# ScalarE takes the magnitudes and scaled values of the last pair of groups, and the third tiles are stored in other portions

## The chip, the cores and the metric

The kernel runs on one core of a Trainium2 chip. The metric is device time in microseconds (us) of one execution, as the median of several. Five engines share the core's on-chip memory: TensorE (PE, matrix products; PEld is its weight load), VectorE (DVE), ScalarE (ACT), GpSimd (POOL), and SyncE (SP), which in this kernel does nothing but issue transfers. Engines run their own instruction streams and meet only at semaphores. Transfers to and from the chip's main memory are issued by SP (and a few by ACT) and carried out by 16 DMA engines; in the profile they are queue q1 (issued by SP) and q10 (issued by ACT).

## The reference, cut to what matters

The input is 32 sequences of 750 frames with 8 channels. Patches of 16 frames at a stride of 8 give 92 tokens of 128 values for each sequence, 2944 tokens in all.

```
h = patches @ W + b                                # [32, 92, 128]
h = h + attention(layernorm(h))                    # gated attention, squared relu scores
y = layernorm(h)
x_scale = 448 / max|y|   over all tokens           # one number for the whole tensor
w_scale = 448 / max|weight|
q  = fp8_e4m3(clip(y * x_scale))                   # rounded to 8-bit floating point
wq = fp8_e4m3(clip(weight.T * w_scale))
h = h + (q @ wq.T) / (x_scale * w_scale)           # float32 result, [32, 92, 128]
```

What matters for the change is the last part: since `x_scale` needs the maximum over all tokens, none of the rounding to 8 bits can begin before the attention of all tokens is done.

## The kernel before, in words

The 32 sequences are handled as 8 groups of 4 (G = 8); a group has T = 4 x 92 = 368 tokens, laid out as three tiles of 128 rows, of which the third begins at token 240 and so repeats 16 rows of the second. Two neighbouring groups make a pair (PAIRS = 4). A software pipeline over the groups, with the order of every engine written out by hand in `step`, does projection, attention and the second layernorm; it leaves the normalised rows transposed in `yT` (128 x 2944, one column per token) and the residual `h2` (128 rows, three tiles of 128 columns per group).

After that comes the end phase, which the change touches. Its order is written out engine by engine.

VectorE reduces the maximum (lines 1129 to 1144) and from it makes `xmag`, the scale and its relatives. The rounding to 8 bits is done by a trick on float32 numbers: a "coarse" value that holds the exponent of y is added to y scaled, which drops the bits that don't fit, and is subtracted again. There are two ways in the kernel to get there:

- Way one, for pairs 0 and 3. ScalarE makes |y| in bf16 (`magnitudes`, line 644, one instruction per group, before the scale is known). VectorE makes `coarse` from it (`coarser`, line 1146), then `summed` = y * scale + coarse (`sums`, line 1152), then `yq` = summed - coarse (`differences`, line 1158).
- Way two, for pairs 1 and 2. ScalarE makes coarse and scaled values in two instructions over the whole pair of 736 columns (`magnitude_and_scaled`, line 733: lines 738 and 739). VectorE has two instructions left: `summed` = max(coarse, least) - scaled (line 1172) and `yq` = max(coarse, least) - summed (line 1176).

VectorE does pair 0, 1, 2, 3 in this order. The last pair goes in pieces: sums of its first group, differences of its first group, sums of its second group, and the differences of the second group in columns 0 to 255 and 256 to 367. The semaphore `yq_ready` counts the pieces.

TensorE (lines 572 to 585) goes through the groups n = 0 to 7, three products of a tile each with `wout`, into a bank of its own for each group, in which the residual stands already (`residual`). After the products of group n it raises `ffn_ready`. The third tile of group 7 goes into bank 0 again, as the last product of all.

ScalarE (lines 741 to 751) does `magnitude_and_scaled(1)`, then `wout`, then `magnitude_and_scaled(2)`, then, in the order of n, the copy of each bank back to `h2` (line 749, which raises `out_ready`); the last copy of group 7 has two tiles only, its third is copied by VectorE (line 1185, `last_ready`). Then ScalarE issues the store of group 7's first two tiles itself (line 751).

SP (lines 307 to 316) waits for `out_ready` of group n and issues `store_tiles(n)`, the first two tiles of a group (256 rows of 512 bytes, 128 KB), for n = 0 to 6. The third tiles, of which only the last 112 rows are stored, go in portions over several groups (`store_ends(lo, hi)`, 56 KB per group): groups 0 to 3 behind n = 3, groups 4 and 5 behind n = 5, groups 6 and 7 at the end, behind `last_ready`. SP works this list strictly in order. The kernel ends when all eleven stores have reported.

Of the kernel before, what the change touches and what calls it, by code (L numbers as in the profile page):

```python
# [32 lines left out]
G = SEQS // GB  # L33
PAIRS = G // 2
T = GB * S
# [20 lines left out]
def build(nc, patches, tok_w, uv_t, uv_b, o_t, ffn_w, cols, rows, bias_t, consts, out):  # L56
    ctx = ExitStack()
    with ctx:
# [87 lines left out]
        def sems(*names):  # L146
            return [sem(name) for name in names]
# [33 lines left out]
        yabs_ready, split_coarse, scaled_ready, coarse_ready, sum_done, yq_ready = sems("yabs_ready", "split_coarse", "scaled_ready", "coarse_ready", "sum_done", "yq_ready")  # L181
# [31 lines left out]
        def wait(eng, s, value):  # L213

            if not isinstance(value, int) or value > 0:
                eng.wait_ge(s, value)
# [10 lines left out]
        def steps(eng, step, to=G):  # L227

            for k in range(FIRST, to + 1):
                step(Group(0, k))  # L230
# [24 lines left out]
        def store_tiles(eng, n):  # L255

            rows_of = h2[:, bass.ts(n, NT * D)].rearrange("p (j d) -> p j d", j=NT)
            eng.dma_start(out[n * T:n * T + 256, :].rearrange("(j p) d -> p j d", p=128),
                          rows_of[:, 0:2, :]).then_inc(out_done, 16)

        def store_ends(eng, lo, hi):

            rows_of = h2[:, lo * NT * D:hi * NT * D].rearrange("p (g j d) -> p g j d", g=hi - lo, j=NT)
            to = out[lo * T:hi * T, :].rearrange("(g t) d -> g t d", g=hi - lo)
            eng.dma_start(to[:, 256:T, :].rearrange("g t d -> t g d"), rows_of[REPEAT:128, :, 2, :]).then_inc(out_done, 16)
# [11 lines left out]
        @block.sync  # L277
        def _(sp):
            def load_x(g):
                sp.dma_start(xT[g.par][:, :], patches[:, bass.ts(g.n, T)]).then_inc(x_in[g.par], 16)  # L280

            load_x(Group(0, 0))
            sp.dma_start(wuv[:, :], uv_t).then_inc(uv_in, 16)
            sp.dma_start(con[:, :], consts).then_inc(con_in, 16)
            load_x(Group(0, 1))
            sp.dma_start(col[:, :], cols).then_inc(col_in, 16)
            sp.dma_start(biasT[:, :], bias_t).then_inc(bias_in, 16)
            sp.dma_start(wo[:, :, :], o_t.rearrange("(c p) d -> p c d", p=128)).then_inc(wo_in, 16)
            sp.dma_start(wffn[:, :], ffn_w).then_inc(ffnw_in, 16)

            def step(k):
                g = k + 3
                if g.there() and g.c >= 2:
                    wait(sp, h_ready, g.n - 1)
                    load_x(g)
                g = k + 1
                if g.there() and not g.last():


                    wait(sp, silu_done, 5 * g.n + 1)  # L300
                    for lo, hi in ((0, 64), (64, 0)):
                        sp.dma_start(bswp[g.par][lo:lo + 64, :], base[g.par][hi:hi + 64, :]).then_inc(swapped[g.par], 16)

            steps(sp, step)


            for n in range(G - 1):
                sp.wait_ge(out_ready, n + 1)
                store_tiles(sp, n)
                if n == 3:  # L310
                    store_ends(sp, 0, 4)
                if n == 5:
                    store_ends(sp, 4, 6)
            sp.wait_ge(last_ready, 1)
            store_ends(sp, 6, 8)
            sp.wait_ge(out_done, 16 * (G + 3))


# [270 lines left out]
        def _(act):  # L589
# [54 lines left out]
            def magnitudes(g):  # L644

                if g.there():
                    wait(act, yT_ready, g.n + 1)
                    run(yabs[:, bass.ts(g.n, T)], yT[:, bass.ts(g.n, T)], ACT.Abs, scale=FP8_MAX * SHIFT).then_inc(yabs_ready, 1)
# [78 lines left out]

            magnitudes(Group(0, G - 2))  # L730
            magnitudes(Group(0, G - 1))

            def magnitude_and_scaled(q):

                y = yT[:, q * 2 * T:(q + 1) * 2 * T]
                act.wait_ge(yT_ready, 2 * q + 2)
                act.wait_ge(scales_ready, 2)
                run(coarse[q][:, :], y, ACT.Abs, scale=xmag[:, 7:8]).then_inc(split_coarse, 1)
                run(scaled[q][:, :], y, ACT.Copy, scale=xmag[:, 2:3]).then_inc(scaled_ready, 1)
# [4 lines left out]
            run(wout[:, :], wq[:, :], ACT.Copy, scale=xmag[:, 4:5]).then_inc(wout_ready, 1)  # L744
            magnitude_and_scaled(2)
            for n in range(G):
                act.wait_ge(ffn_ready, n + 1)
                width = NT * D if n < G - 1 else (NT - 1) * D
                run(h2[:, n * NT * D:n * NT * D + width], ffn_ps[n][:, 0:width], ACT.Copy).then_inc(out_ready, 1)
# [93 lines left out]
        def _(dve):  # L843
# [301 lines left out]

            def coarser(q):

                dve.wait_ge(yabs_ready, 2 if q == 0 else 4)
                v.tensor_scalar(coarse[q][:, :], yabs[:, q * 2 * T:(q + 1) * 2 * T], xmag[:, 6:7],  # L1149
                                ROUNDER * LEAST_EXPONENT, ALU.mult, ALU.max).then_inc(coarse_ready, 1)  # L1150

            def sums(q, lo, hi):
                dve.wait_ge(coarse_ready, 1 if q == 0 else 2)
                dve.wait_ge(yT_ready, 2 * q + 2)
                v.scalar_tensor_tensor(summed[q][:, lo:hi], yT[:, q * 2 * T + lo:q * 2 * T + hi], xmag[:, 2:3],  # L1155
                                       coarse[q][:, lo:hi], ALU.mult, ALU.add).then_inc(sum_done, 1)

            def differences(q, lo, hi, needs):
                dve.wait_ge(sum_done, needs)
                v.tensor_tensor(yq[q][:, lo:hi], summed[q][:, lo:hi], coarse[q][:, lo:hi],  # L1160
                                ALU.subtract).then_inc(yq_ready, 1)

            coarser(0)
            dve.wait_ge(scales_ready, 1)
            sums(0, 0, 2 * T)
            v.tensor_scalar(xmag[:, 4:5], xmag[:, 1:2], 1.0 / FP8_MAX, wmag[:, 3:4], ALU.mult, ALU.mult).then_inc(gain_out, 1)  # L1166
            differences(0, 0, 2 * T, 1)
            least = ROUNDER * LEAST_EXPONENT
            for q in range(1, PAIRS - 1):
                dve.wait_ge(split_coarse, q)  # L1170
                dve.wait_ge(scaled_ready, q)
                v.scalar_tensor_tensor(summed[q][:, :], coarse[q][:, :], least, scaled[q][:, :],  # L1172
                                       ALU.max, ALU.subtract).then_inc(sum_done, 1)
                dve.wait_ge(sum_done, q + 1)
                for lo, hi in ((0, 2 * T),) if q < PAIRS - 2 else ((0, T), (T, 2 * T)):
                    v.scalar_tensor_tensor(yq[q][:, lo:hi], coarse[q][:, lo:hi], least, summed[q][:, lo:hi],  # L1176
                                           ALU.max, ALU.subtract).then_inc(yq_ready, 1)
            coarser(PAIRS - 1)
            sums(PAIRS - 1, 0, T)
            differences(PAIRS - 1, 0, T, PAIRS)  # L1180
            sums(PAIRS - 1, T, 2 * T)
            differences(PAIRS - 1, T, T + 256, PAIRS + 1)
            differences(PAIRS - 1, T + 256, 2 * T, PAIRS + 1)
            dve.wait_ge(ffn_ready, G + 1)
            v.tensor_copy(h2[:, (G * NT - 1) * D:G * NT * D], ffn_ps[0][:, 0:D]).then_inc(last_ready, 1)  # L1185

# [46 lines left out]
```

## Time and profile before

| | us |
|---|---|
| median of 3 runs (101.67 to 101.78) | 101.7 |
| the profiled execution | 102.2 |
| its span, from first to last instruction | 100.2 |
| busy in the span: PE | 91.0 |
| busy in the span: DVE | 78.3 |
| busy in the span: ACT | 64.9 |
| busy in the span: POOL | 51.9 |

The granted clock of TensorE is 1.00 over the whole span. The page of the profile gives the busy share of each engine in 40 equal slices of some 2.5 us, the busy share of the DMA engines in the same slices, a chain of the work that ended last (followed back from the last instruction to what released it), groups of instructions with mean duration and idle time ahead of them, and the transfers by line with their sizes. Idle time of an engine that sets nothing costs nothing; busy shares are averages over stages with different limits.

### The profile page before, as it was taken

What the parts mean: (1) busy time and instruction counts of PE and PEld (TensorE: products, weight loads), DVE (VectorE), ACT (ScalarE), POOL (GpSimd) and SP (SyncE); (2) the same over time, 40 slices, a digit from 0 to 9 for tenths busy, and PEclk for the clock granted to TensorE, in tenths of its full rate; (3) what the DMA queues carried; (4) which work ended last, traced back from release to release, by engine and by line L of the source; (5) the groups of instructions that cost most, each with busy time, mean ns of one, the idle gap of its engine ahead of it and who ended that gap; (6) DMA issues with size and microseconds to landing.
All of it is one profiled execution on the core that took longest, in us unless ns stands there. A gap on an engine that the chain in (4) does not pass through costs nothing. (4 is left out here: it accounts for less than half of the span.)

```text
span 100.2 us, 2054 instructions
## 1 busy us (share of the span) xinstructions
PE 91.0 (91%) x665; PEld 81.8 (82%) x665; DVE 78.3 (78%) x273; ACT 64.9 (65%) x151; POOL 51.9 (52%) x63
## 2 busy tenths in 40 slices
PE   5989997979999999999999999899899999949950
PEld 2667696969799999999999999799799985628840
DVE  4579667487886987998698699489999987699930
ACT  3505888694795789399399758966836115897630
POOL 5095535428169938938974993891719154000000
PEclk9999999999999999999999999999999999999999
DMA  2950014041032006004201200300000000001694
GB/s 48 335 161 0 0 37 113 7 93 61 0 78 72 3 7 151 0 0 84 73 0 27 52 3 0 75 7 0 0 0 0 0 7 0 3 0 53 179 264 107
DMA packets 6494, 5.25 MB, mean 52 GB/s; under 512 B 850, under 2 KB 6354, under 8 KB 6484
## 3 DMA queue, kind: packets, MB, share of 16 engines
q1 hardware_dynamic: 6064, 4.93, 18.8%
q10 hardware_dynamic: 420, 0.20, 0.7%
q8 instruction: 5, 0.08, 0.3%
q14 instruction: 5, 0.04, 0.1%
HBM read 2.30 MB, written 1.51 MB: 38 GB/s over the span
## 5 line engine op out<-in xcount | busy, mean ns | idle before, releaser
L511 PE MATMUL bank<-kern,vv 92*128 92x92 f32 x128 | 15.6, 275 | 1.3 <-ACT kern L626 1.3
L511 PEld LDWEIGHTS bank<-kern,vv 92*128 92x128 f32 x128 | 14.9, 192 | 1.9 <-issue 1.9
L777 POOL TENSOR_TENSOR pcos<-base,con 128x368 f32<-128x368 f32 x8 | 7.8, 974 | 14.4 <-ACT base L608 14.4
L805 POOL TENSOR_SCALAR yn<-h,mv,rr 128x128 f32<-128x128 f32 x18 | 14.2, 798 | 1.0 <-POOL rr L795 1.0
L923 DVE SCALAR_TENSOR_TENSOR prod<-bank,uT 128x368 f32<-128x368 f32 x16 | 8.5, 535 | 6.1 <-PE bank L511 6.1
L608 ACT ACTIVATE uT<-bank 128x368 f32<-128x368 f32 x14 | 6.4, 476 | 9.2 <-PE bank L332 9.1
L795 POOL TENSOR_TENSOR rr<-powin,expo 128x3 f32<-128x3 f32 x8 | 7.2, 900 | 7.7 <-DVE powin L970 7.7
L540 PE MATMUL bank<-wo,prod 128*128 128x128 f32 x84 | 10.5, 275 | 0.0
L540 PEld LDWEIGHTS bank<-wo,prod 128*128 128x128 f32 x84 | 10.3, 191 | 0.0
L818 POOL TENSOR_TENSOR rr<-powin,expo 128x6 f32<-128x6 f32 x7 | 9.6, 1377 | 1.2 <-DVE powin L1050 1.2
L786 POOL TENSOR_TENSOR psin<-bswp,con 128x368 f32<-128x368 f32 x8 | 7.9, 987 | 4.0 <-DMA bswp<-base 4.0
L608 ACT ACTIVATE vv<-bank 92x512 f32<-92x512 f32 x16 | 9.1, 588 | 0.7 <-PE bank L332 0.3
L451 PE MATMUL bank<-wtok,xT 128*128 128x128 f32 x48 | 8.5, 323 | 0.9 <-ACT h L634 0.5
L451 PEld LDWEIGHTS bank<-wtok,xT 128*128 128x128 f32 x48 | 7.3, 225 | 2.5 <-DMA wtok<-tok_w 1.0
L634 ACT ACTIVATE h<-bank,nm,ra 128x128 f32<-128x128 f32 x24 | 9.2, 460 | 0.0
L570 PE MATMUL bank<-wout,yq 128*128 128x128 f32 x48 | 6.6, 283 | 1.7 <-DVE yq L1160 1.6
L570 PEld LDWEIGHTS bank<-wout,yq 128*128 128x128 f32 x48 | 5.7, 191 | 2.9 <-ACT wout L744 1.9
L668 ACT ACTIVATE xn<-bank,nm,rr 128x128 f32<-128x128 f32 x21 | 8.1, 459 | 0.0
L330 PE MATMUL bank<-xnTh,wuvh 128*128 128x368 f32 x21 | 8.0, 383 | 0.0
L330 PE MATMUL bank<-wuvh,xnTh 128*92 128x256 f32 x28 | 8.0, 286 | 0.0
L331 PE MATMUL bank<-wuvh,xnTl 128*92 128x256 f32 x28 | 7.9, 281 | 0.0
L332 PE MATMUL bank<-wuvl,xnTh 128*92 128x256 f32 x28 | 7.8, 280 | 0.0
(151 smaller groups left out, 236.5 us busy)
## 6 DMA issues: line engine op xcount, KB each, us to landing
xT<-patches SPq DMA_DIRECT2D x8, 184.0 KB, 2.6
bswp<-base SPq DMA_DIRECT2D x14, 92.0 KB, 2.1
out<-h SPq DMA_DIRECT2D x7, 128.0 KB, 1.9
wuv<-uv_t SPq DMA_DIRECT2D x1, 320.0 KB, 3.2
out<-h SPq DMA_DIRECT2D x1, 224.0 KB, 2.6
out<-h SPq DMA_DIRECT2D x2, 112.0 KB, 2.6
con<-consts SPq DMA_DIRECT2D x1, 156.0 KB, 3.5
wo<-o_t SPq DMA_DIRECT2D x1, 128.0 KB, 3.1
```

The costliest lines, as they stand in the source:

```text
L330: mm(to, w[0], x[0], start=first, stop=False)
L331: mm(to, w[1], x[0], start=False, stop=False)
L451: mm(ps[:, j * D:(j + 1) * D], xT[g.par][:, t0:t0 + 128], wtok[:, :], start=(j == 0), stop=False)
L511: last = mm(per_batch(kv_ps[c], b), vv[g.par][:, b, c * 128:(c + 1) * 128], per_batch(kern[g.par], b), start=True, stop=True)
L540: last = mm(so_ps[:, j * D:(j + 1) * D], prod[g.par][:, c, t0:t0 + 128], wo[:, c, :], start=False, stop=(j == NT - 1 and c == 1))
L570: return mm(bank_[:, lo:lo + D], yq[q][:, t0:t0 + 128], wout[:, :], start=False, stop=stop)
L608: run(to, src, ACT.Silu, **kw).then_inc(silu_done, 1)
L634: last = run(h2[:, bass.ds(g.n * (NT * D) + j * D, D)], h_ps[g.par][:, j * D:(j + 1) * D], ACT.Identity, scale=ra1[g.par][:, j:j + 1], bia ...
L668: last = run(xn[g.par][:, j, :], h_ps[g.par][:, j * D:(j + 1) * D], ACT.Identity, scale=gain[:, j:j + 1], bias=offset[:, j:j + 1])
L805: last = nc.gpsimd.tensor_scalar(yn[g.par][:, j, :], h2[:, (g.n * NT + j) * D:(g.n * NT + j + 1) * D], mv2[g.par][:, j, 0:1], rr2[g.par][: ...
L818: nc.gpsimd.tensor_tensor(rr1[g.par][:, :], powin1[g.par][:, :], expo[:, :], ALU.pow).then_inc(pow1_ready, 1)
L923: v.scalar_tensor_tensor(prod[g.par][:, c, :], kv_ps[c][:, 0:T], 1.0 / D, uT[g.par][:, c, :], ALU.mult, ALU.mult).then_inc(prod_ready, 1)
```

## The change

ScalarE's two `magnitudes` instructions for groups 6 and 7, which stood ahead of `magnitude_and_scaled(1)`, go. Instead it does `magnitude_and_scaled(3)`, two instructions over 736 columns, inside the loop of copies, between the copies of groups 1 and 2. VectorE handles pair 3 by way two: one `summed` over the whole pair, and three `yq` pieces of the same widths as before. SP's second portion of third tiles grows to groups 4 to 6 and moves behind n = 6; the last portion is group 7 alone.

```diff
             store_tiles(sp, n)
             if n == 3:
                 store_ends(sp, 0, 4)
-            if n == 5:
-                store_ends(sp, 4, 6)
+            if n == 6:
+                store_ends(sp, 4, 7)
         sp.wait_ge(last_ready, 1)
-        store_ends(sp, 6, 8)
+        store_ends(sp, 7, 8)

-            magnitudes(Group(0, G - 2))
-            magnitudes(Group(0, G - 1))
-
             def magnitude_and_scaled(q):
...
             magnitude_and_scaled(2)
             for n in range(G):
+                if n == 2:
+                    magnitude_and_scaled(PAIRS - 1)
                 act.wait_ge(ffn_ready, n + 1)

             def coarser(q):
-                dve.wait_ge(yabs_ready, 2 if q == 0 else 4)
+                dve.wait_ge(yabs_ready, 2)
...
-            for q in range(1, PAIRS - 1):
+            for q in range(1, PAIRS):
                 dve.wait_ge(split_coarse, q)
                 dve.wait_ge(scaled_ready, q)
                 v.scalar_tensor_tensor(summed[q][:, :], coarse[q][:, :], least, scaled[q][:, :],
                                        ALU.max, ALU.subtract).then_inc(sum_done, 1)
                 dve.wait_ge(sum_done, q + 1)
-                for lo, hi in ((0, 2 * T),) if q < PAIRS - 2 else ((0, T), (T, 2 * T)):
+                for lo, hi in (((0, 2 * T),), ((0, T), (T, 2 * T)), ((0, T), (T, T + 256), (T + 256, 2 * T)))[q - 1]:
                     v.scalar_tensor_tensor(yq[q][:, lo:hi], coarse[q][:, lo:hi], least, summed[q][:, lo:hi],
                                            ALU.max, ALU.subtract).then_inc(yq_ready, 1)
-            coarser(PAIRS - 1)
-            sums(PAIRS - 1, 0, T)
-            differences(PAIRS - 1, 0, T, PAIRS)
-            sums(PAIRS - 1, T, 2 * T)
-            differences(PAIRS - 1, T, T + 256, PAIRS + 1)
-            differences(PAIRS - 1, T + 256, 2 * T, PAIRS + 1)
```

## Rows read from the trace of the kernel before

**Rows 1.** The page, busy tenths in 40 slices: mean of the 16 DMA engines.
```profile
DMA  2950014041032006004201200300000000001694
```
**Rows 2.** The chain that ended last, in order of time: start us, us, what.
```profile
93.10 0.34 DVE coarse L1149
...
94.10 0.56 DVE yq L1160
94.65 0.04 issue
94.69 0.94 PE bank L570 x6
...
95.67 0.95 PE bank L570 x6
96.61 0.02 issue
96.64 0.29 DVE h L1185
```
**Rows 3.** VectorE's groups by form, 86 to 101 us.
```profile
L1172 DVE SCALAR_TENSOR_TENSOR summed<-coarse,scaled 128x736 f32<-128x736 bf16 x2 | 1.8, 917 | 0.0
L1155 DVE SCALAR_TENSOR_TENSOR summed<-yT,xmag,coarse 128x368 f32<-128x368 f32 x2 | 1.2, 598 | 0.0
L1176 DVE SCALAR_TENSOR_TENSOR yq<-coarse,summed 128x368 f32<-128x368 bf16 x2 | 1.0, 537 | 0.0
```
**Rows 4.** ScalarE's timeline: start us, us, instruction, [idle before it, releaser].
```profile
87.18 0.91 ACT L738 ACTIVATE coarse<-yT,xmag 128x736 bf16<-128x736 f32 x1 [0.16 <-DVE xmag L1144]
...
89.88 0.89 ACT L739 ACTIVATE scaled<-yT,xmag 128x736 f32<-128x736 f32 x1
90.68 0.47 ACT L749 ACTIVATE h<-bank 128x384 f32<-128x384 f32 x1
91.21 0.49 ACT L749 ACTIVATE h<-bank 128x384 f32<-128x384 f32 x1
92.27 0.49 ACT L749 ACTIVATE h<-bank 128x384 f32<-128x384 f32 x1 [0.57 <-PE bank L570]
...
94.50 0.49 ACT L749 ACTIVATE h<-bank 128x384 f32<-128x384 f32 x1 [0.18 <-PE bank L570]
95.67 0.49 ACT L749 ACTIVATE h<-bank 128x384 f32<-128x384 f32 x1 [0.68 <-PE bank L570]
96.41 0.38 ACT L749 ACTIVATE h<-bank 128x256 f32<-128x256 f32 x1 [0.26 <-PE bank L570]
```
**Rows 5.** TensorE's timeline: twelve instructions of line 570 in a row.
```profile
92.96 1.50 PE L570 MATMUL bank<-wout,yq 128*128 128x128 f32 x12
```
**Rows 6.** All stores to the output: duration of their issue in ns, and landing.
```profile
L258 SPq DMA_DIRECT2D out<-h x7: 372/401/540, 91.2 to 96.2; - x7
L265 SPq DMA_DIRECT2D out<-h x3: 335/467/490, 93.9 to 97.0; - x3
...
DMA to landing us min/median/max: 1.8/2.2/2.8
```
**Rows 7.** SP's timeline: the store of group 2, and the last store.
```profile
92.78 0.37 SPq L258 DMA_DIRECT2D out<-h  x1
...
96.95 0.34 SPq L265 DMA_DIRECT2D out<-h  x1
```
**Rows 8.** Stretches: us, busy time by engine (instructions), PEclk, DMA share, GB/s.
```profile
93.30:93.60 0.30, 0.30 (x5) 0.30 (x4) 0.26 (x2) 0.13 (x1) 0.00 (x0) 1.00 0.00 0
94.30:97.70 3.40, 2.03 (x14) 1.49 (x12) 1.75 (x5) 1.39 (x4) 0.00 (x0) 1.00 0.93 250
96.00:96.75 0.75, 0.60 (x6) 0.41 (x4) 0.11 (x1) 0.49 (x2) 0.00 (x0) 1.00 1.06 309
97.70:98.90 1.20, 0.00 (x0) 0.00 (x0) 0.00 (x0) 0.00 (x0) 0.00 (x0) 1.00 0.80 211
98.90:99.30 0.40, 0.00 (x0) 0.00 (x0) 0.00 (x0) 0.00 (x0) 0.00 (x0) 1.00 0.10 28
```

## The prediction, made before the changed kernel was run

> **What bounds the kernel now.** The change touches only the end phase, so that phase alone is read, from its last event backwards. The page comes first: over the last three slices the DMA engines are busy at 6, 9 and 4 tenths, as nowhere else behind the loads at the start [rows 1], so the end is a stretch of stores. The chain of waits comes second, because it says who made the last data: VectorE is its engine until 94.65, with `coarse` of the last pair at 93.10 and the first `yq` piece done at 94.65; then TensorE does the products of groups 6 and 7, and VectorE copies the last tile from 96.64 to 96.93 [rows 2]. The timeline of SP comes third: its last store is issued at 96.95, as soon as that copy allows [rows 7]. From there to the end of the span at 100.2 are 3.25 us in which no engine computes. A chain of instructions can't tell what they are made of; the table of stretches can. The DMA engines are busy at 0.93 and move 250 GB/s from 94.30 to 97.70, 0.80 and 211 GB/s to 98.90, then 28 GB/s until 99.30 [rows 8]. So from 94.30 on there are two bounds side by side: the chain of computing that ends at 96.93, and a queue of stores that has been full since 94.30 and would not be empty much earlier if the chain were shorter. A gain in the first is worth nothing unless the second moves with it.
>
> **ScalarE's two magnitudes at the front: nothing.** The instruction behind them, `coarse` of pair 1 at 87.18, waits for VectorE's scale, not for them [rows 4]. Without them ScalarE idles that much longer. VectorE's `coarser(0)` waits for the same two counts as before.
>
> **ScalarE's two instructions in the loop of copies.** The copy of group 1 ends at 91.21 + 0.49 = 91.70. An instruction that has nothing to wait for starts 0.09 before the end of the one ahead of it (89.88 + 0.89 = 90.77 against 90.68) [rows 4]. With 0.91 and 0.89 from the same rows, `coarse` of pair 3 runs from 91.61 to 92.52 and `scaled` from 92.43 to 93.32. Behind them on ScalarE are queued the copies of groups 2 to 7, and for these SP's stores wait. Group 2's copy starts at 93.23 and ends at 93.72, against 92.27 + 0.49 = 92.76 now: 0.96 later. Their data are ready by then, so copies 3 and 4 follow at a distance of 0.40 and end at about 94.12 and 94.52; copy 5 starts at 94.50 as before [rows 4]. The delay is worked off by group 5 in ScalarE, but the stores have been late meanwhile.
>
> **VectorE's last pair.** It is free at 93.10 and now waits for `scaled`: 93.32 and 0.04 of passing on makes 93.36 [rows 2]. One sum of the pair costs 0.92, the first `yq` piece 0.54 [rows 3], with 0.02 of issue between: done at 94.84, where coarse, sum and difference of one group are done at 94.65 now [rows 2]. The first piece is 0.19 late. The second and third pieces follow within another 0.54 each at most and no longer wait for a second sum of 0.60 [rows 3].
>
> **TensorE.** The products of group 6 start at 94.88. Those of group 7 have their data when group 6 is through, so the twelve instructions run in a row, 1.50 [rows 5] and about 0.10 for the slower first pair, and end at 96.48, against 95.67 + 0.95 = 96.62 now [rows 2]. The chain of computing gains some 0.1: a late start, then no gap. Group 6's copy, released by its 0.94 of products at 95.82, ends at 96.34 instead of 95.67 + 0.49 = 96.16, group 7's at about 96.71 instead of 96.41 + 0.38 = 96.79 [rows 2, 4], VectorE's copy at 96.79 instead of 96.93 [rows 2].
>
> **SP's list.** A store of two tiles takes SP some 0.37 to 0.54 to issue, a portion of third tiles 0.34 to 0.49 [rows 6]. Store 2 goes out at 93.74 instead of 92.78 [rows 7]; stores 3, the first portion, 4 and 5 follow with no pause, since their copies are done, until about 95.97. Store 6 goes at 96.36, the portion of groups 4 to 6 at 96.77, and that of group 7, whose data are ready at 96.79, is held up behind it until 97.28: 0.33 later than the last store now [rows 7]. The moved portion is the reason; the earlier copy gives nothing.
>
> **The queue of stores.** Before, store 2 was issued at 92.78 and nothing moved until 93.60 [rows 7, 8]: I take 0.85 from issue to first data. From store 2 to the end six stores of 128 KB and eight third tiles of 56 KB have to move, 1216 KB or 1.245 MB. Now they begin at 93.63; changed, at 94.59, 0.96 later. A queue that is always full ends later by as much as it starts later. Two things come off. The queue has a thin place at about 94.3 ahead of store 3 (0.1, read from the start of the full stretch [rows 8]), which closes when stores come in faster than they move. And at the end, 0.25 MB now move at 211 instead of 250 GB/s in 97.70 to 98.90; with more stacked up I let them go at 250, which gives back 0.2 [rows 8]. The sum is 0.96 - 0.1 - 0.2 = 0.66. By the other way round, 1.245 MB at 250 GB/s from 94.59 end at 99.57, with the thin last 0.4 at 99.97, against 99.30 [rows 8]: 0.67. Since group 7's portion gives each DMA engine half the work of the portion that stands last now, I take a little off for the thin end and forecast 0.6.
>
> The bounds of this term are the rates of the rows. At 309 GB/s, the best stretch, the end would be 94.59 + 4.03 + 0.4 = 99.0, so -0.3; at 211 throughout, 94.59 + 5.90 + 0.4 = 100.9, so +1.6. The point between gain and loss is 1.245 MB / (99.30 - 0.40 - 94.59) = 289 GB/s. I stay by 250, since it is the mean over the only long full stretch, with both kinds of store in it.
>
> Here a rule speaks otherwise. Rows first: the best stretch had 309 GB/s, the long one 250 [rows 8]. The Trainium skill, "DMA: Bandwidth & Descriptors", section "Where 436 GB/s comes from", says that between main memory and on-chip memory it is the memory's share of one core that binds, about 358 GB/s. By that rate the 1.245 MB would take 3.5 us, an estimate from that page, the queue would be empty when the last store comes, and the change would not be paid for in stores. No row here reaches it, and the measured rates decide.
>
> **Sum.** The profiled execution took 102.2 with a span of 100.2, the median of the runs is 101.7; the difference goes on top of the median: 101.7 + 0.6 = 102.3.
>
> **Rivals.**
>
> *Forecast, chance 0.70.* The full queue of stores, started 0.96 later, ends 0.3 to 1.0 later: 102.0 to 102.7, likeliest 102.3.
>
> *The stores keep up, chance 0.12, on the other side.* The DMA engines move the stacked stores faster than 289 GB/s, and what counts is the last store by itself. It is issued at 97.28 and, being only 56 KB with no queue ahead, lands in the least time of all stores, 1.8 instead of 2.8 [rows 6]: 99.08 against 96.95 + 2.8 = 99.75, at best -0.7; with the queue at 309 GB/s, -0.3. I give it -0.4: 101.3. For it speaks the stretch from 96.00 to 96.75, when the queue was deepest and the rate 309; against it that the rest of the full stretch, without that part, has 0.85 - 0.23 MB in 2.65 us, 234 GB/s [rows 8], and that behind the issue of store 6 there are now 128 KB of group 7 and two third tiles to move, 240 KB, and in the change 128 KB and four third tiles, 352 KB.
>
> *The two cancel, chance 0.13.* At about 280 GB/s, 94.59 + 4.45 + 0.4 = 99.4 is 0.1 behind 99.30: 101.8. The late start is then paid from the thin places of the queue. For it speaks that the queue of now has thin places before 94.30 and behind 97.70; against it that they make only 0.3 by the account above.
>
> *The stores go worse than before, chance 0.05.* If the portion over three groups is moved at the slow rate of 211 and SP takes 0.5 for each issue instead of 0.4, the last issue is at 97.6 and the end at about 100.5, +1.2: 102.9.
>
> **How the numbers follow.** A change of 0.2% is 0.2 us, about what a measurement of this kernel can tell from none. Slower by more than that: the forecast and the worst case, 0.75. Within it: 0.15, the case of cancelling and the edge of the forecast. Faster: 0.10, most of the second rival. The range for 8 in 10 reaches from 101.6, inside the case of cancelling, to 102.7.
>
> **What would show it.** In the trace of the changed kernel: the copy of group 2 ending at about 93.7 and store 2 issued right behind it, both 0.96 later than before; copy 5 at its old place; VectorE's sum of pair 3 starting at about 93.36, released by ScalarE; group 6's first product at about 94.88 and group 7's following with no gap; the last store issued at about 97.28 behind the larger portion; the DMA engines full from about 94.6 to beyond 99.3. Wrong it would be if the DMA engines thin out before 97.3, if the rate of the full stretch lies above 289 GB/s, or if the last data land before 99.3.

## The result, and the profile after

The changed kernel takes 102.84 us as the median of 4 runs (102.65 to 102.97), against 101.69 (101.61 to 101.78) for the kernel before. The ratio of the compared runs is 1.0091, with a 95% interval of 1.0052 to 1.0129: slower by 0.93 us, with 0.5 to 1.3 as its bounds. The forecast was slower by 0.6, to 102.3, in a range of 101.6 to 102.7. The plain quotient of the two medians is 1.0113, inside that interval. By the ratio, 101.69 x 1.0091 = 102.62 lies in the range; the raw median lies 0.14 above it. The profiled execution took 102.86, with a span of 100.9.

ScalarE's timeline of the changed kernel, with the columns of [rows 4]:

```profile
90.65 1.01 ACT L748 ACTIVATE h<-bank 128x384 f32<-128x384 f32 x2
91.56 0.90 ACT L735 ACTIVATE coarse<-yT,xmag 128x736 bf16<-128x736 f32 x1
92.36 0.90 ACT L736 ACTIVATE scaled<-yT,xmag 128x736 f32<-128x736 f32 x1
93.16 0.48 ACT L748 ACTIVATE h<-bank 128x384 f32<-128x384 f32 x1
...
94.47 0.49 ACT L748 ACTIVATE h<-bank 128x384 f32<-128x384 f32 x1
95.88 0.49 ACT L748 ACTIVATE h<-bank 128x384 f32<-128x384 f32 x1 [0.93 <-PE bank L570]
96.33 0.38 ACT L748 ACTIVATE h<-bank 128x256 f32<-128x256 f32 x1
```

The two instructions stand between copies 1 and 2, and copy 2 starts at 93.16 instead of 92.27 [rows 4]. Copy 5, at 94.47, is back at its old place. In the old timeline copy 2 waited for TensorE; here no wait stands beside it, so its data were ready and ScalarE itself was late.

The end of the chain that ended last:

```profile
92.46 0.81 ACT scaled L736
...
93.36 0.94 DVE summed L1171
...
94.32 0.55 DVE yq L1175
94.87 0.04 issue
94.91 1.62 PE bank L570 x12
96.53 0.02 issue
96.55 0.29 DVE h L1178
```

ScalarE has come into the chain, ahead of VectorE's sum. The twelve instructions of TensorE are now one block, where [rows 2] had two with a gap for VectorE. The chain ends at 96.84 instead of 96.93: shorter by some 0.1, in a kernel that is 0.9 slower. So the loss lies behind the chain, and SP's list and the DMA engines are what to read next. First SP's timeline, then its summary of the stores (duration of the issue in ns; time to landing in us):

```profile
93.66 0.37 SPq L258 DMA_DIRECT2D out<-h  x1
...
96.40 0.37 SPq L258 DMA_DIRECT2D out<-h  x1
96.81 0.47 SPq L265 DMA_DIRECT2D out<-h  x1
97.33 0.51 SPq L265 DMA_DIRECT2D out<-h  x1
```

```profile
L258 SPq DMA_DIRECT2D out<-h x7: 372/405/538, 91.1 to 96.4; - x7
L265 SPq DMA_DIRECT2D out<-h x3: 474/489/505, 94.6 to 97.3; - x3
...
DMA to landing us min/median/max: 1.9/2.5/3.1
```

Store 2 goes out at 93.66 instead of 92.78, the last one at 97.33 instead of 96.95 [rows 7], and the worst landing is 3.1 instead of 2.8 [rows 6]. The stretches, with the columns of [rows 8]:

```profile
93.20:94.40 1.20, 1.20 (x12) 1.04 (x10) 1.01 (x2) 1.20 (x4) 0.00 (x0) 1.00 0.00 0
94.60:98.00 3.40, 1.60 (x12) 1.41 (x12) 1.07 (x4) 1.19 (x3) 0.00 (x0) 1.00 0.96 263
98.00:98.40 0.40, 0.00 (x0) 0.00 (x0) 0.00 (x0) 0.00 (x0) 0.00 (x0) 1.00 0.92 243
98.40:99.20 0.80, 0.00 (x0) 0.00 (x0) 0.00 (x0) 0.00 (x0) 0.00 (x0) 1.00 0.93 227
99.20:100.20 1.00, 0.00 (x0) 0.00 (x0) 0.00 (x0) 0.00 (x0) 0.00 (x0) 0.83 0.23 65
```

From 93.20 to 94.40 no byte moves. Packet by packet the gap reaches from 93.20 to 94.55, 1.35 us; before it reached from 93.24 to 93.67, 0.43 us. Then the DMA engines are busy at 0.96 until 98, and they are not done until about 100.1. The last row is a thin end as in 98.90 to 99.30 before, but a long one: 65 GB/s over a whole microsecond. (The granted clock of 0.83 in that row is a mean: it is 1.00 at first and 0.50, the lower of the two levels, in the row at 99.88 below. TensorE did its last product at 96.5 and has nothing to do there.)

The portions can be followed roughly by counting packets. A two-tile store is 272 packets (256 rows of 512 bytes and 16 reports of 4 bytes, which I read as one from each DMA engine), a portion 112 per group and 16. If q1's packets are taken in order of their start, and the stores in order of their issue, these are the first and last start of each store:

```
                 copy 0    store 6 (128 KB)   behind it on q1
before            90.68    97.27 to 97.99     groups 6,7: 98.00 to 99.29
changed           90.65    97.51 to 98.32     groups 4-6: 98.32 to 99.22, group 7: 99.22 to 100.13
e2 (see below)    90.50    97.84 to 98.63     groups 6,7: 98.63 to 99.55
e10 (see below)   90.43    97.16 to 97.91     groups 6,7: 97.92 to 98.87
```

The borders are rough, since one engine may still be at an old store when another begins the next: a block holds between 12 and 22 reports instead of 16. At the very end this matters. By the count group 7's 56 KB take 0.9 us in the change, but the packets themselves say otherwise. From 99.88 on they come one at a time, 0.023 to 0.024 us apart, as from a single engine: three rows and a report at 99.96, then seven rows, and the last report of all at 100.13. Seven rows are a sixteenth of group 7's 112. So the last engine moved its share of group 7's portion in 0.17 us and was late because until 99.96 it still had rows of the portion of groups 4 to 6. The stretches of the changed kernel bear this out, as one busy engine of 16 is a share of 0.06:

```profile
99.20:99.60 0.40, 0.00 (x0) 0.00 (x0) 0.00 (x0) 0.00 (x0) 0.00 (x0) 1.00 0.43 119
99.88:100.14 0.26, 0.00 (x0) 0.00 (x0) 0.00 (x0) 0.00 (x0) 0.00 (x0) 0.50 0.07 20
```

The thin end is the backlog of a few late engines, and at last of one. The last packet starts 9.49 us behind copy 0, against 8.61 before: 0.88 later, nearly the whole of the loss.

### The profile page after: what moved, and what is told of

It reads as the page before. It is cut to its first block and busy times, and to the rows that moved or that the text cites. A ratio compares the mean times of both kernels' runs of the same rounds, so it can differ in the third digit from the quotient of the medians.

```text
span 100.9 us, 2052 instructions
## 1 busy us (share of the span) xinstructions
PE 90.1 (89%) x665; PEld 81.0 (80%) x665; DVE 77.7 (77%) x271; ACT 65.3 (65%) x151; POOL 52.0 (52%) x63
## 3 DMA queue, kind: packets, MB, share of 16 engines
HBM read 2.30 MB, written 1.51 MB: 38 GB/s over the span
```

## The experiments

The runs set three theories against each other. Theory A: the stores start late because copy 2 is late. Theory B: the moved and resized portions behind store 6 are the loss. Theory C, from e6 on: the work of the engines itself is slower. All comparisons are with the kernel before on the same chip in the same job; its median there was 101.9 to 102.0. The early phase shifts by some tenths between profiles, so times in two of them are compared by their distance from the start of copy 0 (90.68 before [rows 4]).

**e1, the portions alone.**

```diff
-                if n == 5:
-                    store_ends(sp, 4, 6)
+                if n == 6:
+                    store_ends(sp, 4, 7)
             sp.wait_ge(last_ready, 1)
-            store_ends(sp, 6, 8)
+            store_ends(sp, 7, 8)
```

> The kernel before with only SP's portions of third tiles changed (groups 4 to 6 behind store 6, group 7 alone at the end); the engines' work is that of before. Theory A (the stores start late): the stores of groups 2 to 5 keep their old times, so there is little to lose, at most +0.2 us (101.9). Theory B (the moved portion is the loss: 352 KB instead of 240 KB stand behind store 6, and the queue has nothing to do for a moment before them): most of the loss of the change shows here, +0.5 or more (102.2 or more).

Ratio 1.0024 (0.9997 to 1.0052), median 102.08: +0.24 us, and the interval just holds no change. This run doesn't decide: theory A's +0.2 and theory B's +0.5 both lie inside the interval, -0.03 to 0.53 us. In its profile the last packet starts 8.58 us behind copy 0 (99.57 - 90.99), against 8.61 before, so there the portions alone delay nothing.

**e2, the engines alone.** The changed kernel with the old lines of SP in place of the new ones.

> The changed kernel with the old portions of third tiles (groups 4 and 5 behind store 5, groups 6 and 7 at the end): only the work of ScalarE and VectorE is changed. Theory A: copy 2 still ends about 0.9 us later than before, the queue of stores starts that much later, so the loss stays, +0.6 to +0.9 (102.3 to 102.6). Theory B: the queue catches up, since more is stacked in it, and without the moved portion the end is at most +0.2 from before (101.9 or less).

Ratio 1.0046 (1.0022 to 1.0071), median 102.37: +0.47 us. This is a loss clear of noise with nothing of the portions in it, so theory B is not enough by itself. Its middle value is below theory A's lower edge of 0.6, which the interval of 0.22 to 0.72 still holds. Copy 2 was 0.93 late here (93.02 - 90.50 = 2.52 against 92.27 - 90.68 = 1.59), so about half of the lateness is won back.

```profile
93.02 0.48 ACT L748 ACTIVATE h<-bank 128x384 f32<-128x384 f32 x1
```

```profile
97.14 0.49 SPq L265 DMA_DIRECT2D out<-h  x1
```

The last store is issued at 97.14, 6.64 behind copy 0, where the change has 6.68 and the kernel before 6.27. So it is held up nearly as long with the old portions: the late start of SP's list is enough for that.

**e3, the delay alone.** Two instructions of ScalarE whose results nobody reads, ahead of copy 2 in the kernel before.

```diff
             for n in range(G):
+                if n == 2:
+                    y = yT[:, 6 * T:8 * T]
+                    run(scaled[3][:, 0:2 * T], y, ACT.Copy, scale=xmag[:, 2:3])
+                    run(scaled[0][:, 0:2 * T], y, ACT.Copy, scale=xmag[:, 2:3])
                 act.wait_ge(ffn_ready, n + 1)
```

> The kernel before with two unused instructions of ScalarE over 736 columns ahead of copy 2 (their results are read by nobody): the copies are as late as in the change, VectorE's and TensorE's work and the portions are those of before. Theory A: +0.6 to +1.0 (102.3 to 102.7), without the 0.1 that the chain of computing gains in the change. Theory B: at most +0.3 (102.0).

Ratio 1.0055 (1.0028 to 1.0082), median 102.42: +0.56 us. Copy 2 starts 2.51 behind copy 0 (at 90.97), 0.92 later than before:

```profile
93.48 0.48 ACT L753 ACTIVATE h<-bank 128x384 f32<-128x384 f32 x1
```

VectorE, TensorE and the portions are those of before, so a late copy 2 alone makes a loss of this size. The estimate lies 0.09 above that of e2, as the 0.1 that the chain gains in e2 would have it, though the two intervals overlap widely.

**e4, halves.** ScalarE's two instructions cut in halves of 368 columns, for group 6 ahead of copy 2, for group 7 ahead of copy 4, with VectorE's sum cut to match; old portions.

```diff
+                if n == 2:
+                    magnitude_and_scaled(PAIRS - 1, 0, T)
+                if n == 4:
+                    magnitude_and_scaled(PAIRS - 1, T, 2 * T)
```

> The changed kernel with the old portions, and with ScalarE's two instructions of the last pair halved: those of group 6 ahead of copy 2, those of group 7 ahead of copy 4; VectorE sums group 6 and group 7 apart. From the rows of the change: copy 2 some 0.15 later than before instead of 0.88, copy 4 some 0.4 later, copy 6 some 0.2 earlier, the last tile 0.3 to 0.4 earlier. Theory A (the start of the stores counts, the queue is full to the end): within 0.2 of before, 101.6 to 101.8. Theory B (the queue catches up, the end of the chain and what stands behind store 6 count): the chain's gain shows, 101.3 to 101.4.

Ratio 1.0017 (0.9992 to 1.0041), median 101.94: +0.17, not told apart from no change. The expected gain of the chain did not come: the second halves end so late that VectorE's second sum waits for them, and the last tile is only 0.1 earlier, counted from copy 0. So this run doesn't decide between the theories. With two thirds of copy 2's lateness gone, most of the loss of e2 is gone too by the middle values, though the two intervals overlap.

**e5 and e6, no third tiles.** The kernel before and the changed kernel, both without any `store_ends`.

> The kernel before without any store of third tiles (448 KB of the output are left out), to be set against e6. With three of eleven stores and 30% of the bytes gone, the queue is empty when the last two-tile store is issued at 96.8, and it should land in some 1.9 us: 0.8 to 1.0 us faster than before (100.7 to 100.9).

> The changed kernel without any store of third tiles. If the loss of the change lies in the queue of stores, by its late start (theory A) or by what stands behind store 6 (theory B), it is gone here, as the queue is empty at the end in both: within 0.2 of e5, rather 0.1 faster, since the chain of computing ends 0.1 earlier. If the loss lies in the work of the engines (theory C: ScalarE, VectorE and TensorE slow each other, or the copies come too late), it stays: 0.4 or more above e5.

e5: ratio 0.9896 (0.9857 to 0.9935), median 100.88. e6: ratio 0.9909 (0.9875 to 0.9942), median 100.97. The two are 0.13% apart, well inside both intervals, which reach some 0.4% either way. All of the engines' change is in e6, the late copy 2 included, and it costs nothing that can be measured once the queue is nearly empty at the end. The stretches and landings, e5 first:

```profile
97.00:98.00 1.00, 0.00 (x0) 0.00 (x0) 0.00 (x0) 0.00 (x0) 0.00 (x0) 1.00 0.70 214
98.00:98.50 0.50, 0.00 (x0) 0.00 (x0) 0.00 (x0) 0.00 (x0) 0.00 (x0) 1.00 0.03 8
```

```profile
DMA to landing us min/median/max: 1.8/1.8/1.9
```

and e6:

```profile
97.00:98.00 1.00, 0.00 (x0) 0.00 (x0) 0.00 (x0) 0.00 (x0) 0.00 (x0) 1.00 0.83 250
98.00:98.50 0.50, 0.00 (x0) 0.00 (x0) 0.00 (x0) 0.00 (x0) 0.00 (x0) 1.00 0.09 25
```

```profile
DMA to landing us min/median/max: 1.8/1.9/2.0
```

A store of 128 KB lands in 1.8 to 2.0 us when little is in its way. With the third tiles the two-tile stores of the kernel before took up to 2.6, and its last portion 2.8 [rows 6]. Theory C, that the engines slow each other, asked for 0.4 or more above e5, and the single runs of e6 lie 0.07 above those of e5 on average: it is not borne out.

**e7, portions by GpSimd.** The changed kernel with `store_ends(0, 4)` and `store_ends(4, 7)` issued by GpSimd, the last by SP.

> The changed kernel with the portions of groups 0 to 3 and 4 to 6 issued by GpSimd, which is idle by then, at the same counts; the last portion stays with SP. SP's stores 4 and 5 are then issued some 0.5 and 0.5 us earlier, the last portion 0.4 to 0.5 earlier. If SP's list (back to back from 93.66 to 96.20 in the change, and the last portion held up to 97.33) is part of the loss, half of it comes back: 102.1 to 102.3. If the DMA engines alone are the bound, nothing: 102.5 or more.

Ratio 1.0061 (1.0033 to 1.0090), median 102.46: +0.62. The interval overlaps with that of the change, so this is not shown to help. In its profile SP issues the last portion at 96.77 instead of 97.33, and the last packet of SP's queue starts 8.82 us behind copy 0 (99.36 - 90.54), against 9.49 in the change. But the last data of all are now those of GpSimd's own portion of groups 4 to 6: issued at 96.58, first packet at 98.42, last at 99.72, 9.18 behind copy 0. What SP's list gains, GpSimd's late portion takes back in part, so this run doesn't tell what an earlier issue by SP alone is worth.

**e8, halves and GpSimd.** e4 with the portions of groups 0 to 3 and of 4 and 5 by GpSimd.

> e4 (halved instructions of ScalarE, old portions) with the portions of groups 0 to 3 and of 4 and 5 issued by GpSimd. If SP's list holds the stores up, up to 0.3 faster than e4 (101.4 to 101.6); if the DMA engines are the bound, the same as e4 (101.8 to 101.9).

Ratio 0.9988 (0.9964 to 1.0012), median 101.87: the same as before, and neither of the expectations can be set apart from e4's interval.

**e9, moved only.** The kernel before with the portion of groups 4 and 5 behind store 6.

```diff
-                if n == 5:
+                if n == 6:
                     store_ends(sp, 4, 6)
```

> The kernel before with the portion of groups 4 and 5 behind store 6 instead of store 5, and nothing else; the last portion stays groups 6 and 7. As in e1, 352 KB stand behind store 6 instead of 240 KB. If that is what cost in e1, the loss is the same here, +0.2 to +0.4 against before; if it was the new sizes (three groups, one group), within 0.1 of before.

Ratio 1.0005 (0.9978 to 1.0033), median 101.99: +0.05. By what I wrote beforehand the sizes, not the move, would be the cost in e1. The intervals of e1 and e9 overlap, so this is a leaning and not a finding; in the profiles the last packet starts 8.58 (e1) and 8.62 (e9) behind copy 0, neither later than the 8.61 of before by more than 0.01.

**e10, half of the change.** Only group 6 goes by way two, with instructions over 368 columns as in e4; group 7 keeps its magnitudes at the front, where ScalarE idles, and VectorE's coarse, sum and difference. Old portions. The lines added to the changed kernel, cut:

```diff
+            magnitudes(Group(0, G - 1))
...
+                if n == 2:
+                    magnitude_and_scaled(PAIRS - 1, 0, T)
...
+            v.scalar_tensor_tensor(summed[q][:, 0:T], coarse[q][:, 0:T], least,
+                                   scaled[q][:, 0:T], ALU.max, ALU.subtract).then_inc(sum_done, 1)
+            v.tensor_scalar(coarse[q][:, T:2 * T], yabs[:, 7 * T:8 * T], xmag[:, 6:7],
+                            ROUNDER * LEAST_EXPONENT, ALU.mult, ALU.max).then_inc(coarse_ready, 1)
+            v.scalar_tensor_tensor(yq[q][:, 0:T], coarse[q][:, 0:T], least, summed[q][:, 0:T],
+                                   ALU.max, ALU.subtract).then_inc(yq_ready, 1)
+            sums(q, T, 2 * T)
+            differences(q, T, T + 256, q + 2)
+            differences(q, T + 256, 2 * T, q + 2)
```

> Old portions; of the last pair only group 6 goes by way two, with ScalarE's two instructions over 368 columns ahead of copy 2 (0.6 each in e4); group 7 stays with magnitudes at the front and VectorE's coarse, sum and differences. Copy 2 some 0.3 later than before, the others at their old times, the last tile some 0.25 earlier. If the queue of stores is the bound, within 0.1 of before; if the chain of computing still counts beside it, 0.2 faster.

Ratio 0.9967 (0.9941 to 0.9992), median 101.49: faster than the kernel before by 0.33 us, with an interval that just leaves out no change. Its chain, SP's timeline and the stretches:

```profile
92.88 2.10 PE bank L570 x18
94.98 0.04 issue
95.01 0.95 PE bank L570 x6
95.96 0.02 issue
95.99 0.29 DVE h L1194
```

```profile
92.83 0.37 SPq L258 DMA_DIRECT2D out<-h  x1
...
96.45 0.49 SPq L265 DMA_DIRECT2D out<-h  x1
```

```profile
97.00:98.00 1.00, 0.00 (x0) 0.00 (x0) 0.00 (x0) 0.00 (x0) 0.00 (x0) 1.00 1.02 295
98.00:98.50 0.50, 0.00 (x0) 0.00 (x0) 0.00 (x0) 0.00 (x0) 0.00 (x0) 1.00 0.84 203
98.50:99.00 0.50, 0.00 (x0) 0.00 (x0) 0.00 (x0) 0.00 (x0) 0.00 (x0) 1.00 0.16 45
```

Copy 0 starts at 90.43, so the last tile is ready 5.85 us behind it instead of 6.25 (96.93 - 90.68), the last portion is issued 6.02 behind it instead of 6.27, and store 2 goes out 2.40 behind it instead of 2.10. A last tile 0.4 earlier at the price of 0.3 for one early store comes with 0.3 less in the median, and with a last packet 0.17 earlier behind copy 0 in the profile. The kernel before has a thin place there which e10, with 295 GB/s from 97 to 98, does not:

```profile
97.50:97.80 0.30, 0.00 (x0) 0.00 (x0) 0.00 (x0) 0.00 (x0) 0.00 (x0) 1.00 0.57 166
```

That the earlier last tile is what fills it is my reading; no run moves the last tile alone.

**e11 and e12, GpSimd again.** e10 and the kernel before, both with the portions of groups 0 to 3 and of 4 and 5 by GpSimd.

> e10 with the portions of groups 0 to 3 and of 4 and 5 issued by GpSimd. Against e10: the same if the DMA engines alone bound the stores; 0.2 to 0.3 faster if SP's list holds stores up, as e8 against e4 (ratios 0.9988 and 1.0017) suggests.

> The kernel before with the portions of groups 0 to 3 and of 4 and 5 issued by GpSimd. SP's list is not what holds stores up in the kernel before (each store goes out as its copy ends), so the same as before within 0.2; if it is faster by 0.2 or more, the gain of e8 came from GpSimd's portions and not from the halved instructions.

e11: ratio 1.0037 (1.0011 to 1.0063), slower than e10 by 0.7%. e12: ratio 1.0063 (1.0038 to 1.0089), median 102.42, +0.64, against an expectation of no change. Both expectations missed. The stores of e12:

```profile
L266 POOL DMA_DIRECT2D out<-h x2: 679/803/927, 94.0 to 95.5; - x2
...
DMA to landing us min/median/max: 1.8/2.9/3.7
```

A portion issued by GpSimd takes 0.68 to 0.93 us to issue, and the worst landing is 3.7 instead of 2.8 [rows 6]. Both of its portions took 3.7, where SP's portions of the same bytes took 2.6 and 2.4. The first packet comes 1.51 us behind the start of the issue (93.99 to 95.50), against 0.89 for store 2 of the kernel before (92.78 to 93.67). The cost is not general: in e8 against e4 the same move made no difference that can be told from none.

**The runs side by side.** The start of the last packet behind copy 0, from one profile each, and the time, by the ratio; both in us, against the kernel before:

```
              last packet   time
change          +0.88        +0.93
e1              -0.02        +0.24
e2              +0.44        +0.47
e3              +0.38        +0.56
e4              +0.14        +0.17
e7              +0.57        +0.62
e9              +0.02        +0.05
e10             -0.17        -0.33
e12             +0.41        +0.64
```

The two columns go together within 0.3. By and large, then, what a run loses or gains shows in when the queue of stores is done.

## Why the prediction came out as it did

*What bounds the kernel: half right.* The stretch of stores was rightly read as a bound: without the third tiles no loss can be measured (e5 and e6), and with them the last packet is late by nearly the whole loss. But the sentence that a shorter chain is worth nothing unless the queue moves with it failed. In e10 the chain is 0.4 shorter and the kernel 0.33 faster although store 2 is 0.3 late. What I gave too little weight is the thin place near 97.70 [rows 8], 166 GB/s from 97.50 to 97.80: the queue runs thin as the last stores come, so their time of issue seems still to count.

*ScalarE, VectorE, TensorE, SP: right in order and size, with one wrong reason.* Copy 2 ended at 93.64 (forecast 93.72), copy 5 was in its old place, the sum started at 93.36 (93.36), the products at 94.91 (94.88), the chain ended at 96.84 (96.79), and the last store was issued at 97.33 (97.28), held up behind the larger portion. "The moved portion is the reason; the earlier copy gives nothing" does not hold as the reason: behind copy 0 the last store is issued at 6.68 in the change, at 6.64 in e2 with the old portions and a late start, and at 6.43 in e1 with the new portions alone, against 6.27 before. Of the three signs of being wrong none came: the DMA engines were busy at 0.96 until 98, at 263 GB/s and not above 289, and the last data came at 100.1.

*The queue starts 0.96 late and gives little of it back: the mechanism right, the term mis-sized.* The first data of store 2 came at 94.55 (94.59). I let 0.3 be won back, for a loss of 0.66. e2 and e3 measure what is left of about 0.9: 0.47 and 0.56, so some 0.35 to 0.45 was won back by the middle values; 0.66 lies inside both intervals. The rate of the full stretch was 263 GB/s, not the 250 that I held to the end. That a stacked queue moves faster, as the row with 309 in [rows 8] hints, was not tested by itself.

*The thin end: wrong in its sign.* "Since group 7's portion gives each DMA engine half the work of the portion that stands last now, I take a little off for the thin end and forecast 0.6." The thin end grew from 0.4 us to 1.0. Half of the work it is, seven rows for an engine in 0.17 us, but that does not set the end: the last engine came to these rows only at 99.97, late from the portion of groups 4 to 6. What is left of the loss, 0.93 less the 0.47 of e2, is 0.46 by the middle values, and e1 gives 0.24 for the portions alone, with none in its profile. If the portions cost anything, then rather on top of a late start than alone. But the interval of e1 holds zero, and that of e2 (0.22 to 0.72) overlaps that of the change (0.5 to 1.3). So it is shown that the late start costs by itself (e2, e3); that the portions cost is not.

So the sum came as near as it did partly by luck: by the middle values too much was charged for the late start, and a small gain was booked for the new portions, where 0.46 of loss remains that the late start does not account for.

*The rivals.* That the stores keep up, for a gain, is out: no run in which copy 2 was 0.9 late was as fast as the kernel before, except e6, where 30% of the bytes were left out. Cancelling is what e4 and e8 look like, with the delay cut to a third. The worst case had the right feature, SP at some 0.5 for an issue, and its 102.9 is near the raw median of 102.84; but it rests on a rate of 211, and the change had 227 or more until the thin end.

*The faster rate.* The full stretches read here had 250 GB/s before [rows 8], 263 in the change and 295 in e10. The Trainium skill, "DMA: Bandwidth & Descriptors", section "Where 436 GB/s comes from", has about 358 GB/s as what the memory allows one core. The traces do not bear out, for these stores, that this is what binds.

*What stays open:* why single engines finish late, so that the end of the stores has a thin tail of 0.4 to 1.0 us. The profile does not name the engine of a packet. Also open is whether the new portions cost anything on top of a late start: e2 and the changed kernel were not run side by side in one job.

## What to carry to other kernels

When a kernel ends in a queue of stores, an instruction put ahead of an early copy is not free because its engine catches up later: ask when the store that hangs on that copy goes out, and what the queue does meanwhile. Then read the queue up to the last byte. Where it runs thin ahead of the last stores, the time of the last tile seems to count as well, and half of a change, the half that fills idle places without making a copy much later, can win where the whole loses (e10, by a small margin). And count the last packets one by one before a slow end is put down to the store that comes last: here it was an engine late with the one before.

## What was not expected of the hardware

- GpSimd as issuer of two portions made the kernel before 0.63% slower (0.38 to 0.89), though GpSimd was idle and SP had less to do; the worst landing rose from 2.8 to 3.7 us, and the first packet came 1.5 us behind the issue instead of 0.9.
- A start 0.9 us later for the last 1216 of 1472 KB cost only about 0.5 at the end (e2, e3).
- In the change the first and the last DMA engine were done some 0.9 us apart, although the last one needed only 0.17 us for its rows of the last portion.
